# DLRM tower on one core: Gram chunks of a tile placed among the next tile's steps, and gathers that also wait for PE

## The diff under test

Step G of a tile moves into the next tile's steps, between its fills; there is one more round of steps behind the last tile. The turn of a tile's pairs moves one tile later, the layers are placed anew, and the 384 samples of the last job become two jobs, of 256 and 128. The four gathers of a fill wait for one-hot products (tile 1), for transposed fills (tile 2), or for Gram chunks as well (tile 3 on). ScalarE splits two tables at the start and each further one behind a product copy; VectorE takes its steps in the order of the same list. The dense load and the store stand elsewhere in SyncE's loop.

```diff
--- before.py
+++ after.py
@@ -49,7 +49,7 @@
 ACT = mybir.ActivationFunctionType
 
 
-JOBS = [(b, 0, SB) for b in range(NB - 1)] + [(NB - 1, 0, SB - P)]
+JOBS = [(b, 0, SB) for b in range(NB - 1)] + [(NB - 1, 0, 2 * P), (NB - 1, 2 * P, 3 * P)]
 TAIL_JOB = (NB - 1, SB - P, SB)
 
 
@@ -74,43 +74,62 @@
 def tile_steps(t):
 
 
+
     b, u = divmod(t, BT)
     T = [("T", t, c) for c in range(TF)]
-    G = [("G", t, c) for c in range(GC)]
-    Z = [("Z", t - 1)]
-    P1 = [("P", t + 1)] if t + 1 < TILES else []
-    O = [("O", b + 1, m) for m in range(NO)] if b + 1 < NB else []
-    L = [("L", b - 1, 1, m) for m in range(M1)] + [("L", b - 1, 2, m) for m in range(M2)] + [("L", b - 1, 3, 0)]
-    if b == 0:
-        L = []
+    PL = [("P", t)]
+    G = [("G", t - 1, c) for c in range(GC)]
+    Z = [("Z", t - 2)]
+    O = [("O", b + 1, m) for m in range(NO)] if b + 1 < NB else [()] * NO
+
+    def L(job):
+        return [("L", job, 1, m) for m in range(M1)] + [("L", job, 2, m) for m in range(M2)] + [("L", job, 3, 0)]
+
+    J = L(b - 1) if b >= 1 else [()] * 7
+    K = L(b - 2) if b >= 2 else [()] * 7
     if t == 0:
-        return ([("O", 0, 0), ("O", 0, 1)] + T[0:1] + [("O", 0, 2)] + T[1:2] + [("O", 0, 3)] + T[2:3] + [("O", 0, 4)]
-                + T[3:4] + [("O", 0, 5), ("P", 0)] + T[4:5] + O[0:1] + G[0:1] + P1 + G[1:])
-    if t == TILES - 1:
-        J = [("L", NB - 1, 1, m) for m in range(M1)] + [("L", NB - 1, 2, m) for m in range(M2)] + [("L", NB - 1, 3, 0)]
-        return T[0:2] + L[6:7] + T[2:3] + Z + T[3:4] + J[0:1] + T[4:5] + G + J[1:]
-    if u == 0:
-        return T[0:2] + O[0:1] + T[2:4] + Z + T[4:5] + L[0:1] + G[0:1] + P1 + G[1:2] + L[1:2] + G[2:4]
-    if u == 1:
-        return T[0:2] + O[1:2] + T[2:3] + L[2:3] + T[3:5] + L[3:4] + Z + G[0:1] + P1 + G[1:4]
-    if u == 2:
-        return T[0:2] + O[2:3] + T[2:3] + Z + T[3:4] + L[4:5] + T[4:5] + O[3:4] + G[0:1] + P1 + G[1:2] + L[5:6] + G[2:4]
-    return T[0:2] + O[4:5] + T[2:3] + Z + T[3:4] + O[5:6] + T[4:5] + L[6:7] + G[0:1] + P1 + G[1:4]
+        order = ([("O", 0, 0), ("O", 0, 1)] + T[0:1] + [("O", 0, 2)] + T[1:2] + [("O", 0, 3)] + T[2:3] + [("O", 0, 4)]
+                 + T[3:4] + [("O", 0, 5)] + PL + T[4:5] + O[0:1])
+    elif t == 1:
+        order = PL + T[0:1] + G[0:1] + O[1:2] + T[1:2] + G[1:2] + T[2:3] + G[2:3] + O[2:3] + T[3:4] + G[3:4] + T[4:5]
+    elif t == TILES:
+        N3, N4 = L(NB - 1), L(NB)
+        order = (G[0:1] + K[5:6] + G[1:2] + Z + N3[0:1] + G[2:3] + K[6:7] + N3[1:2] + G[3:4] + N3[2:4] + N4[0:4]
+                 + N3[4:6] + N4[4:6] + N3[6:7] + N4[6:7])
+    elif u == 0:
+        order = PL + T[0:1] + G[0:1] + O[0:1] + T[1:2] + G[1:2] + Z + K[5:6] + T[2:3] + G[2:3] + K[6:7] + T[3:4] + G[3:4] + T[4:5]
+    elif u == 1:
+        order = (PL + T[0:1] + G[0:1] + O[1:2] + T[1:2] + G[1:2] + Z + T[2:3] + O[2:3] + G[2:3] + J[0:1] + T[3:4] + G[3:4]
+                 + J[1:2] + T[4:5])
+    elif u == 2:
+        order = (PL + T[0:1] + G[0:1] + J[2:3] + T[1:2] + G[1:2] + O[3:4] + T[2:3] + J[3:4] + G[2:3] + T[3:4] + Z + G[3:4]
+                 + T[4:5])
+    else:
+        order = (PL + T[0:1] + G[0:1] + O[4:5] + T[1:2] + G[1:2] + Z + T[2:3] + O[5:6] + G[2:3] + J[4:5] + T[3:4] + G[3:4]
+                 + T[4:5])
+    return [s for s in order if s]
+
+
+def vector_steps(t):
+
+    order = []
+    for s in tile_steps(t):
+        if s[0] == "O":
+            chunks = [i for i, other in enumerate(order) if other[0] == "G"]
+            order.insert(chunks[-1] if chunks else len(order), s)
+        elif s[0] == "G":
+            order.append(s)
+    return order
 
 
 def back_uses():
 
-    return [s for t in range(TILES) for s in tile_steps(t) if s[0] in "ZL"] + [("Z", TILES - 1)]
+    return [s for t in range(TILES + 1) for s in tile_steps(t) if s[0] in "ZL"] + [("Z", TILES - 1)]
 
 
 BACK_INDEX = {s: i for i, s in enumerate(back_uses())}
 
 TAIL = [("L", 1, m) for m in range(M1)] + [("L", 2, m) for m in range(M2)] + [("L", 3, 0)]
-
-
-def onehots_of(t):
-
-    return [s for s in tile_steps(t) if s[0] == "O"]
 
 
 def order_of(b, m):
@@ -248,18 +267,19 @@
             load_dense(1)
             for b in range(NB):
                 for m in range(NO):
+                    if m == 1 and b >= 2:
+                        store(b - 2, JOBS[b - 2])
                     if order_of(b + 1, m) + IDB < NO * NB:
                         load_idb(order_of(b + 1, m) + IDB)
-                    if m == 1 and 2 <= b + 1 < NB:
+                    if m == 4 and 2 <= b + 1 < NB:
 
                         sp.wait_ge(back_done, BACK_INDEX[("L", b - 1, 1, M1 - 1)] + 1)
                         sp.wait_ge(placed, BT * b)
                         load_dense(b + 1)
-                if b > 0:
-                    store(b - 1, JOBS[b - 1])
-            store(NB - 1, JOBS[NB - 1])
-            store(NB, TAIL_JOB)
-            sp.wait_ge(y_out, 16 * (NB + 1))
+            for job in range(NB - 2, len(JOBS)):
+                store(job, JOBS[job])
+            store(len(JOBS), TAIL_JOB)
+            sp.wait_ge(y_out, 16 * (len(JOBS) + 1))
 
         @block.gpsimd
         def _(pool):
@@ -269,9 +289,18 @@
                     pool.wait_ge(lo_ready, 2)
                     pool.nop(nofuse=True)
                 for c in range(TF):
-                    if t >= GS:
+
+                    if t == 1:
+                        pool.wait_ge(used, OH_K * (c + 1))
+                        pool.nop(nofuse=True)
+                    elif t == 2:
+                        pool.wait_ge(transposed, c + 1)
+                        pool.nop(nofuse=True)
+                    elif t >= GS:
 
                         pool.wait_ge(transposed, TF * (t - GS) + c + 1)
+                        if GC * (t - GS) + c > 0:
+                            pool.wait_ge(gram_done, GC * (t - GS) + c)
                         pool.nop(nofuse=True)
                     for i in fill_columns(c):
                         f = GATHERED[i]
@@ -365,7 +394,7 @@
                 return ins
 
             pe.wait_ge(ident_ready, 1)
-            for t in range(TILES):
+            for t in range(TILES + 1):
                 for kind, *q in tile_steps(t):
                     if kind == "T":
                         transpose_fill(*q)
@@ -447,14 +476,16 @@
                     act.wait_ge(y_ready, job + 1)
                     act.nop(nofuse=True).then_inc(free, 1)
 
-            for m in range(NO):
-                split_high(m)
-            for t in range(TILES):
+            split_high(0)
+            split_high(1)
+            for t in range(TILES + 1):
                 for kind, *q in tile_steps(t):
                     if kind == "T":
                         copy_fill(*q)
                     elif kind == "O":
                         copy_products(*q)
+                        if q[0] == 0 and q[1] + 2 < NO:
+                            split_high(q[1] + 2)
                     elif kind == "P":
                         place_columns(*q)
                     elif kind == "G":
@@ -470,7 +501,7 @@
             copy_pairs(TILES - 1)
             for i, (_, n, m) in enumerate(TAIL):
                 act.wait_ge(tail_done, i + 1)
-                finish_block(tail_banks[i], TAIL_JOB, NB, n, m, tail_free)
+                finish_block(tail_banks[i], TAIL_JOB, len(JOBS), n, m, tail_free)
 
         @block.vector
         def _(dve):
@@ -519,23 +550,15 @@
                 split_low(m)
                 for k in range(OH_K):
                     build_chunk(0, m, k)
-            for t in range(TILES):
-                ahead = onehots_of(t + 1)[0:1] if t + 1 < TILES else []
-                if t == 0:
-                    for _, b, m in onehots_of(0)[NO:]:
+            for t in range(TILES + 1):
+                for kind, *q in vector_steps(t):
+                    if kind == "G":
+                        copy_gram(*q)
+                    elif not (t == 0 and q[0] == 0):
                         for k in range(OH_K):
-                            build_chunk(b, m, k)
-                else:
+                            build_chunk(*q, k)
+                if t >= 1:
                     pick_pairs(t - 1)
-                    for _, b, m in onehots_of(t)[1:]:
-                        for k in range(OH_K):
-                            build_chunk(b, m, k)
-                for c in range(GC):
-                    copy_gram(t, c)
-                    for _, b, m in ahead:
-                        for k in range(OH_K // GC * c, OH_K // GC * (c + 1)):
-                            build_chunk(b, m, k)
-            pick_pairs(TILES - 1)
 
 
 def windows(z2, row, n):
```

## What the kernel has to compute

```python
# B = 2048 samples, 26 tables of 128-wide rows, one dense vector of 128
e = jnp.stack([tbl_f[ids[:, f]] for f in range(26)], axis=1)      # float32
combined = jnp.concatenate([e, r_dense_x[:, None, :]], axis=1)    # B x 27 x 128
z = jnp.einsum('bfd,bgd->bfg', combined, combined)[:, i<j]        # 351 pairs
h = jnp.concatenate([z, r_dense_x], axis=1)                       # B x 479
h = jnp.maximum(h @ W_top1 + b_top1, 0.0)                         # 512
h = jnp.maximum(h @ W_top2 + b_top2, 0.0)                         # 256
y = h @ W_top3                                                    # B x 1
```

## Where the time went without the edit

| | |
|---|---|
| time, median of 3 | 459.69 us (459.12 to 459.87) |
| the profiled execution's own time | 458.74 us |
| its span | 456.9 us |
| mean granted TensorE clock | 0.933 of full speed |
| PE busy | 357.9 us (78%) |
| PE weight load busy | 276.0 us (60%) |
| VectorE busy | 182.4 us (40%) |
| ScalarE busy | 198.1 us (43%) |
| GpSimd busy | 317.9 us (70%) |
| chain that ended last, by engine | POOL 66%, issue 21%, PE 9%, ACT 1%, DMA 1% |

### Its profile

How to read it: one execution, slowest core, us unless ns; L and a number is a source line. 1 busy time by engine, 2 the same in 40 slices (tenths; PEclk the granted TensorE clock), 3 DMA queues, 4 the chain that set the end, 5 groups by cost and what they waited for, 6 DMA issues and landing times.

```text
span 456.9 us, 5528 instructions
## 1 busy us (share of the span) xinstructions
PE 357.9 (78%) x2036; PEld 276.0 (60%) x2036; DVE 182.4 (40%) x391; ACT 198.1 (43%) x306; POOL 317.9 (70%) x328
## 2 busy tenths in 40 slices
PE   0401999899899988897939989898729975897886
PEld 0301778789796757585826748685716654555635
DVE  0520984495682509055611609164401304040400
ACT  2012226675556436254623446354623445363212
POOL 7777887777777777777777777777777777773000
PEclk9955999999999999999977999999957998898999
DMA  5576532222321222213121221111111111111000
GB/s 123 181 214 171 155 120 78 76 69 77 99 74 54 75 76 75 71 52 93 52 76 57 73 75 57 52 48 48 55 54 52 52 53 52 57 54 29 2 0 0
DMA packets 19276, 33.48 MB, mean 73 GB/s; under 512 B 8800, under 2 KB 9314, under 8 KB 19250
## 3 DMA queue, kind: packets, MB, share of 16 engines
q0 software_dynamic: 10240, 20.99, 16.5%
q1 hardware_dynamic: 9010, 12.15, 9.0%
HBM read 33.11 MB, written 0.01 MB: 72 GB/s over the span
## 4 chain that ended last, share of the span: by engine, by line
POOL 66%; issue 21%; PE 9%; ACT 1%; DMA 1%; POOLq 1%; ACTq 0%
POOL gat L278 66%; PE gram L334 3%; PE back L356 2%; PE back L360 1%; DMA gat<-in_tbl,idx 1%; ACT h L441 1%; PE back L354 1%; PE front L305 0%; PE gram L360 0%; PE back L363 0%; PE front L356 0%; POOLq L121 0%; PE back L346 0%; POOLq L275 0%; ACT ct L419 0%
## 5 line engine op out<-in xcount | busy, mean ns | idle before, releaser
L278 POOL DMA_INDIRECT gat<-in_tbl,idx x320 | 315.8, 987 | 97.8 <-issue 97.2
L496 DVE COPY z<-gram 32x216 f32<-32x216 f32 x128 | 49.1, 384 | 208.1 <-PE gram L334 205.6
L334 PEld LDWEIGHTS gram<-ct 128*128 128x128 f32 x1024 | 117.1, 192 | 11.6 <-ACT ct L419 6.9
L334 PE MATMUL gram<-ct 128*128 128x108 f32 x1024 | 118.2, 275 | 4.3 <-ACT ct L419 4.3
L317 PE MATMUL prod<-ring,tab_hi 125*128 125x512 f32 x192 | 79.2, 412 | 40.9 <-ACT oh L403 27.9
L419 ACT COPY ct<-front 128x512 f32<-128x512 f32 x80 | 82.2, 1079 | 37.6 <-PE front L305 36.9
L488 DVE TENSOR_SCALAR ring<-idb,rowid 125x512 fp32r<-125x512 int32 x192 | 85.4, 498 | 22.2 <-PE prod L319 20.6
L305 PE MATMUL front<-ident,gat 128*128 128x128 f32 x320 | 49.8, 290 | 42.5 <-DMA gat<-in_tbl,idx 39.6
L319 PE MATMUL prod<-ring,tab_lo 125*128 125x512 f32 x192 | 76.7, 399 | 0.0
L305 PEld LDWEIGHTS front<-ident,gat 128*128 128x128 f32 x320 | 38.3, 148 | 55.6 <-DMA gat<-in_tbl,idx 47.4
L317 PEld LDWEIGHTS prod<-ring,tab_hi 125*128 125x128 f32 x192 | 37.3, 194 | 49.7 <-ACT tab_hi L396 26.1
(11 more groups left out here) (43 smaller groups left out, 90.7 us busy)
## 6 DMA issues: line engine op xcount, KB each, us to landing
idb<-in_ids_t SPq DMA_DIRECT2D x24, 256.0 KB, 3.3
gat<-in_tbl,idx POOLq DMA_INDIRECT x320, 2.5
oh<-in_tbl SPq DMA_DIRECT2D x3, 500.0 KB
oh<-in_dense_t SPq DMA_DIRECT2D x4, 256.0 KB, 3.9
gat<-in_tbl SPq DMA_DIRECT2D x2, 500.0 KB
w1z<-in_w SPq DMA_DIRECT2D x1, 702.0 KB
w2s<-in_w SPq DMA_DIRECT2D x1, 512.0 KB
h<-in_tbl SPq DMA_DIRECT2D x1, 500.0 KB
```

What stands on the lines that cost most here:

```text
L278: nc.gpsimd.indirect_dma_start(out=gat[:, t % GS, i, :], out_offset=None, in_=tables[f][:, :], in_offset=bass.IndirectOffsetOnAxis(ap=idx[ ...
L334: ins = nc.tensor.matmul(gram[:, c % 2, i, 0:SPG * NF].rearrange("p (j f) -> p j f", j=SPG), four.rearrange("p j f -> p (j f)"), four[:, : ...
L496: ins = nc.vector.tensor_copy(z1[QUAD * j:QUAD * (j + 1), c * CG:(c + 1) * CG, :], gram[QUAD * j:QUAD * (j + 1), c % 2, :, NF * j:NF * (j ...
```

## Forecast, written ahead of the run

GpSimd was taken to bound the kernel up to its last gather. Behind it, 8.9 us of PE work and 5.2 us of gaps made 14.1 us, on 459.7 giving 473.8; predicted 473.5 us, range 467 to 478.

## Timing with the edit

Run time went up by 4.4%.

The changed kernel takes 479.53 us (median of 10, 478.66 to 483.0), beside 459.75 us for the kernel before on the same chip: a ratio of 1.0436, 95% interval 1.0405 to 1.0468. That is slower, as forecast, but outside the range of 467 to 478 us. The execution in the profile took 481.21 us, its span is 479.4 us, 22.5 us over the span before, at a mean granted TensorE clock of 0.904 of full speed. The medians are only 19.8 us apart, so some 2.7 us of the 22.5 belong to these two executions.

What follows compares the result with a forecast made beforehand.

Steps and rivals of the forecast that it cites:

- the stretch behind the last gather: From the first Gram matmul after GpSimd's last gather to the last turn: 26.9 us before, forecast 14.1 us longer.
- what the new order moves behind the last gather: PE work moved to the kernel's end: 3.6, 1.9, 0.6 and about 2.8 us, together 8.9 us.
- the extra waits for the one PSUM bank: At the end, about fourteen waits for ScalarE of 0.45 to 0.6 us; with the store wait, 9.2 us of gaps for 4.0.
- the one with the store between the two jobs: Near the end, job 4's last copy also waits for job 3's store, about 2.5 us.
- I put zero: GpSimd's new waits cost nothing: one-hot products come some microseconds before their gathers, later releases a tile or more behind GpSimd.
- the queue of table splits on ScalarE was undone: Early on, PE idled from 18.7 to 44.4 us on a product copy behind all table splits; the change removes that queue.
- Gram chunks between fills shorten nothing: Up to the last gather PE has been catching up with the gathers, so chunks placed there gain no time.
- The way to the other side: Slow early gathers lose about 12 us excess, half the bank waits hide: about 458.5 us; faster by over 0.2%, chance 0.04.

## Review

### Why the prediction had the direction and missed the range

**The main cause is the stretch behind the last gather; its sum came out right, its parts less so.** The prediction listed what the new order moves behind the last gather (two blocks of job 2, tile 14's turn, the first block of layer 1) and the extra waits for the one PSUM bank as the last job is split in two, and summed both to 14.1 us. In the profiles the stretch from the first Gram matmul behind the last gather to the last turn grew from 26.9 to 41.3 us, by 14.4 us of the 22.5 us between the two spans. That the sum is so close is in part luck, as two errors cancel. PE's idle gaps in the stretch, added up over its timeline, went from 4.05 to 8.06 us, 4.0 us more where 5.2 had been expected: there are the fourteen waits forecast, but the one with the store between the two jobs, put at about 2.5 us, is 0.93 us for the 0.69 us it had before, as the store landed in 1.08 us. And PE's work grew by 10.4 us where 8.9 had been expected: the two jobs take PE 2.0 us longer than one does for the same columns, for which the sum had no term. With the last 384 samples as one job again the stretch was 5.1 us shorter and the kernel took 475.07 us; with job 2's rest done among tile 15's fills it was 6.2 us shorter and the kernel took 475.75 us.

**The step that failed: "I put zero" on the new waits on GpSimd, and with it that the gathers keep their pace.** The last gather starts 6.4 us later in the profile (and 5.6 and 5.0 us later with the last job whole and with job 2's rest done early, which leave the gathers and their waits as they are), which puts the time over the range. (It started at 415.49 us in the kernel before; the prediction's 414.25 us is the last but one, which no term of its sum rests on.) Two things make it:

- One new wait does stall. The last four gathers of tile 1 wait for the fifth one-hot product, and that product waits for its ids, whose load is queued behind the tables and the weights; VectorE stood 9.38 us for it and GpSimd 4.81 us, 4.5 us over the usual issue; with the last job whole GpSimd stood 2.6 us there, with job 2's rest early 2.1 us. The prediction saw only that the queue of table splits on ScalarE was undone; in the trace of before the late ids did not show, as PE stood until 44.4 us anyway and VectorE came to that field's comparisons only at 56.20 us. In the changed kernel they waited for the ids until 50.01 us. One look at when each thing that PE needs for a product lands would have shown the margin.
- The gathers are slower. Above 0.944 us each they cost 13.7 us before and 15.6 us after. Nor is the stall simply added to this: with the wait of tile 1 taken out, its idle time was gone, the gathers were busy 320.3 us instead of 317.7, and only 2.0 us of the 4.5 reached the last gather; the time was 477.22 us, 1.6 us less by the ratios, which is within the intervals.

The slower gathers come from VectorE's one-hot comparisons. The kernel before did many of them in pairs between Gram copies; the new order of VectorE's list does all eight in one go of 3.3 us, and gathers beside it take up to 1.28 us, at 144 to 150 us of the trace. That the cut into pairs is what made the difference was read from the traces and not run by itself; the share of it behind 100 us is between 1 and 2 us: the gathers that start there have 7.5 us of excess in the kernel before, 8.5 us in the changed one and 9.2 us in the one with three of its costs taken back. With the comparisons of the later blocks cut to 16 of 512 columns (a part left out), the excess fell from 13.7 to 5.9 us in the order of before, 452.57 us, and from 18.2 to 9.3 us in the new order with those three costs taken back (no wait of tile 1, one last job, job 2's rest early), 457.98 us. A rule that fits is in the Trainium skill, SBUF — State Buffer, "SBUF: two separate sides": VectorE in a two-port mode locks GpSimd out of a pair of ports that it needs to write the descriptors of its DMAs. The two runs with short comparisons agree with that, and so does where the slow gathers end, mostly 0.12 us after the end of a VectorE instruction; no run here shows the ports or VectorE's mode. Most gathers beside a burst get in between two comparisons and are late by some 0.34 us at most; others stand to the end of the burst, as the one of 4.00 us beside eight comparisons and three of 2.07 us in the kernel before.

**The claim that Gram chunks between fills shorten nothing** held. With the wait of tile 1 gone, the last job whole and job 2's rest early, and the chunks still between the fills, the kernel took 466.97 us, ratio 1.0164 (1.0128 to 1.02) to the kernel before. Its span was 8.7 us longer: 4.5 us slower gathers, 3.2 us in the last stretch for the turn and the block that still wait there, and 1.0 us as PE reaches the last fill late. With the later comparisons short in both orders, it was still 457.98 us for this one and 452.57 us for that of before.

**The clock** was in no term. PE ran a stretch of about 3 us behind the last turn at 0.58 of full speed in the changed kernel's profile, and the part from the turn to the end was 1.6 us longer, 11.9 us for 10.3. It was 11.9 us with job 2's rest done early as well, and 10.3 us with the last job whole, but also with the wait of tile 1 taken out, where that job is still in two. So the cut of the job alone does not bring it; what made the grant fall was not tested.

**The way to the other side**, slow early gathers losing their excess, went the opposite way: the excess grew. It was misread too: in the kernel before 7.5 us of the 13.7 lie behind the first 100 us, and its slowest gathers, of 2.07 us and not 1.8, at 182 to 312 us.

### What to carry to other kernels

Where one engine's queue bounds a kernel to its last item, reordering the others gains mostly in what comes behind that item, unless it changes the pace of the queue itself: list what comes behind, before and after, and count the steps through a single PSUM bank, as every one adds a wait of its own (0.46 us even at 128 columns here). A new wait on the bounding engine costs nothing only if everything that its release needs, down to the loads in another queue, lands before; look up when they land. And how VectorE's work is cut and placed beside GpSimd's gathers is part of the gathers' price, even if neither waits for the other in the trace.

### What the runs showed of the hardware

- Gathers by indirect DMA take 0.944 us of GpSimd and 0.30 us of issue with remarkable constancy (but for the first, 1.10 us), except beside VectorE's comparisons of 125x512 and its table splits of 125x1024, both in SBUF: then 1.2 to 1.3 us are usual, 2.08 us the longest in most runs, and 4.00 us in one. Most of these longer ones end 0.12 us after such an instruction ends. In the kernel before the excess is 13.7 us in all, and cutting the later comparisons to 16 columns made it 7.4 us faster. VectorE's copies from PSUM and its stream transpose stood beside gathers of 0.94 us (142 to 145 us of the changed kernel's trace).
- The same 384 samples cost PE more in two jobs: a block of layer 2 took 1.99 and 1.16 us for 256 and 128 columns, and 2.85 us for 384.
- A wait that holds gathers back is partly paid for by itself: the first of the gathers held back took 0.94 us behind its wait of 4.81 us, and 2.08 us beside comparisons with the wait taken out; only 2.0 us of the wait reached the last gather.
